# Last layer norm and experts joined in one block, with the weights fetched earlier and first layers between the norm's steps

## The diff under test

`layer_norm`, `expert_norm` and `experts` are replaced by one function with one block, `ffn`. The weights w1 and three of the four w2 lie in the space of `X`, which now spans 128 partitions, and ScalarE's queue fetches them at the start of `attention`; the fourth w2 (`w2_last`) follows in `ffn` on SyncE's queue. The norm's steps are written anew: centre, square and scale are one operation over both halves each; mean and variance have one bank of PSUM each (in `psE`); DVE's order is scale(n), centre(n+2), ScalarE's invert(n), square(n+2), POOL's add_squares(n), add_halves(n+2). After mean(2) and variance(1), TensorE's list has `hidden(0)`, whose six head products each have up to one mean and one variance behind them; then `hidden(1)`, the logits (now in `psE`), `hidden(2)`, and from `outputs(0)` on `hidden(u + 2)` ahead of `outputs(u)`, across images too, with three buffers of `hid`. ScalarE evicts unit 0 and 1 after the last inversion, then takes the gates' exponential, then evicts the rest, without a loop. The normed chunks are laid out chunk by chunk, with a semaphore each. The ranking uses six operations on 4 x 4 comparisons with masks that POOL builds.

```diff
+W2_HELD = 3
+WEIGHT_DMAS = 3 * EXPERTS + W2_HELD
...
+                for e in range(EXPERTS):
+                    act.dma_start(s.w1_head[:, e, :], w.w1[e, 0:128, :]).then_inc(s.weights_in, 16)
+                    tail = w.w1[e, 128:D, :].rearrange("p (j o h) -> p j o h", o=2, h=128)
+                    for o in range(2):
+                        act.dma_start(s.w1_tail[TAIL * o:TAIL * o + TAIL, e, :, :], tail[:, :, o, :]).then_inc(s.weights_in, 16)
+                for e in range(W2_HELD):
+                    act.dma_start(s.w2[:, e, :, :], w.w2[e].rearrange("(t p) d -> p t d", p=128)).then_inc(s.weights_in, 16)
                 half_of(0, 0, 0, None)
...
-def expert_norm(nc, w, s):
...
-        def sync(sp):
-            for e in range(EXPERTS):
-                sp.dma_start(s.w1_head[:, e, :], w.w1[e, 0:128, :]).then_inc(weights_in[0], 16)
...
-                sp.dma_start(s.w2[:, e, :, :], w.w2[e].rearrange("(t p) d -> p t d", p=128)).then_inc(weights_in[0], 16)
-            sp.dma_start(s.b1_rows[:], w.b1.rearrange("e (t p) -> (e t) p", p=128)).then_inc(weights_in[1], 16)
...
-            for b in range(NB):
-                sp.wait_ge(normed, 2 * (b + 1))
-                sp.dma_start(s.z_head[0:HC, b, :], s.Z[:, b, 0, :]).then_inc(moved, 16)
...
-    layer_norm(nc, s, s.Y, s.Z, "lf_", after)
...
+def ffn(nc, w, s):
...
+        NORMS, HIDS, AHEAD = 4, 3, 2
+        Z = sb("Zf", [HC, NB, 2, L])
+        z_head = sb("z_head", [128, NB, L])
+        z_tail = sb("z_tail", [128, NB, L])
+        room = sb("norm_work_f", [128, NORMS, 2, CH])
+        work = room[0:HC, :, :, :]
+        logit_t = room[:, 0, :, :]
+        res = room[0:HC, 1:3, :, :]
+        w2_last = sb("w2_last", [128, HT, D])
...
-        hid = sb("hid", [128, 2, HT, CH])
+        hid = sb("hid", [128, HIDS, HT, CH])
...
+                sp.dma_start(b1_rows[:], w.b1.rearrange("e (t p) -> (e t) p", p=128)).then_inc(b1_in, 16)
+                for n in range(STEPS):
+                    b, cs = n // 2, slice(CH * (n % 2), CH * (n % 2) + CH)
+                    sp.wait_ge(normed, n + 1)
+                    sp.dma_start(z_head[0:HC, b, cs], Z[:, b, 0, cs]).then_inc(moved[n], 16)
+                    sp.dma_start(z_head[HC:128, b, cs], Z[0:128 - HC, b, 1, cs]).then_inc(moved[n], 16)
+                    for o in range(2):
+                        sp.dma_start(z_tail[TAIL * o:TAIL * o + TAIL, b, cs], Z[128 - HC:HC, b, 1, cs]).then_inc(moved[n], 16)
+                    if n == 0:
+                        sp.wait_ge(cleared, 2)
+                        sp.dma_start(gate_w[:, :, 0:EXPERTS], w.gatew.rearrange("(f p) e -> p f e", p=HC)).then_inc(gate_in, 16)
+                        for j in range(4):
+                            sp.dma_start(gate_b[32 * j:32 * j + EXPERTS, :], w.gateb.rearrange("(e o) -> e o", o=1)
+                                         ).then_inc(gate_in, 16)
+                    if n == 1:
+                        sp.dma_start(b2[:], w.b2.rearrange("(o e) d -> o e d", o=1).broadcast_to([128, EXPERTS, D])
+                                     ).then_inc(b2_in, 16)
+                    if n == 2:
+                        sp.dma_start(w2_last[:], w.w2[EXPERTS - 1].rearrange("(t p) d -> p t d", p=128)).then_inc(w2_in, 16)
...
+            @block.gpsimd
+            def _(pool):
+                def add_halves(n):
+                    if n >= NORMS:
+                        pool.wait_ge(normed, n - NORMS + 1)
+                    y = part(s.Y, n)
+                    pool.tensor_tensor(work[:, n % NORMS, 0, :], y[:, 0, :], y[:, 1, :], ALU.add).then_inc(both_ready, 1)
+
+                def add_squares(n):
+                    pool.wait_ge(squared, n + 1)
+                    q = work[:, n % NORMS, :, :]
+                    pool.tensor_tensor(q[:, 0, :], q[:, 0, :], q[:, 1, :], ALU.add).then_inc(sq_ready, 1)
+
+                add_halves(0)
+                add_halves(1)
+                pool.memset(gate_w[:], 0.0).then_inc(cleared, 1)
+                pool.memset(gate_b[:], 0.0).then_inc(cleared, 1)
+                for n in range(STEPS):
+                    add_squares(n)
+                    if n + 2 < STEPS:
+                        add_halves(n + 2)
+                pool.memset(upper[:], 1.0).then_inc(masks, 1)
+                pool.wait_ge(masks, 1)
+                pool.affine_select(out=upper[:], in_=upper[:], compare_op=ALU.is_ge, fill=0.0, base=-1,
+                                   pattern=[[-1, EXPERTS], [1, EXPERTS]], channel_multiplier=0).then_inc(masks, 1)
+                for e in range(EXPERTS):
+                    pool.memset(above[:, e:e + 1], float(EXPERTS - 1 - e)).then_inc(masks, 1)
...
             @block.tensor
             def _(pe):
                 pe.sem_inc(h_done, HT - 1 + START)
-                pe.sem_inc(e_ready, CT + START)
+                pe.sem_inc(e_ready, START)
...
+                def mean(n):
+                    pe.wait_ge(both_ready, n + 1)
+                    if n:
+                        pe.wait_ge(centred, n)
+                    pe.matmul(psE[0:HC, 0, :], s.average[:], work[:, n % NORMS, 0, :], start=True, stop=True).then_inc(mean_ready, 1)
+
+                def variance(n):
+                    pe.wait_ge(sq_ready, n + 1)
+                    if n:
+                        pe.wait_ge(log_ready, n)
+                    pe.matmul(psE[0:HC, 1, :], s.average[:], work[:, n % NORMS, 0, :], start=True, stop=True).then_inc(var_ready, 1)
+
+                def norm_piece(i):
+
+                    if i % 2 == 0 and i // 2 + 3 < STEPS:
+                        mean(i // 2 + 3)
+                    elif i % 2:
+                        variance(i // 2 + 2)
+
+                def hidden(u):
+                    b, c, e = unit(u)
+                    if e == 0:
+                        pe.wait_ge(moved[2 * b + c], 4 * 16)
+                    for i, t in enumerate(TURN):
+                        pe.wait_ge(h_done, u * HT + i + START)
+                        if t == 0:
+                            pe.wait_ge(summed, 1 + max(0, (u - AHEAD) // EXPERTS))
+                        pe.matmul(psH[:, t, :], s.w1_head[:, e, 128 * t:128 * t + 128],
+                                  z_head[:, b, CH * c:CH * c + CH], start=True, stop=False)
+                        if u == 0:
+                            norm_piece(2 * i)
+                            norm_piece(2 * i + 1)
...
+                mean(0)
+                pe.wait_ge(b1_in, 16)
+                pe.transpose(psH[:, 1, 0:EXPERTS * HT], b1_rows[:], s.ident[0:EXPERTS * HT, 0:EXPERTS * HT]).then_inc(b1_turned, 1)
+                mean(1)
+                variance(0)
+                mean(2)
+                variance(1)
+                pe.wait_ge(s.weights_in, WEIGHT_DMAS * 16)
+                pe.wait_ge(b1_turned, 2)
+                hidden(0)
+                hidden(1)
+                pe.wait_ge(normed, STEPS)
...
+                pe.wait_ge(w2_in, 16)
+                hidden(2)
                 pe.wait_ge(gates_ready, 1)
+                for u in range(UNITS_F):
+                    if 0 < u < UNITS_F - AHEAD:
+                        hidden(u + AHEAD)
+                    outputs(u)
+                    if unit(u)[2] == EXPERTS - 1:
+                        turn_back(u)
             @block.scalar
             def _(act):
+                def square(n):
+                    act.wait_ge(centred, n + 1)
+                    nc.scalar.activation(work[:, n % NORMS, :, :], part(Z, n), ACT.Square).then_inc(squared, 1)
+
+                def evict(u):
+                    e = unit(u)[2]
+                    if u >= HIDS:
+                        act.wait_ge(e_ready, (u - HIDS + 1) * CT + START)
+                    for i, t in enumerate(TURN):
+                        act.wait_ge(h_ready, u * HT + (i + 1))
+                        nc.scalar.activation(hid[:, u % HIDS, t, :], psH[:, t, :], ACT.Gelu,
+                                             bias=b1[:, HT * e + t:HT * e + t + 1]).then_inc(h_done, 1)
+
+                def invert(n):
+                    act.wait_ge(var_ready, n + 1)
+                    d = work[:, n % NORMS, 1, :]
+                    nc.scalar.activation(d, psE[0:HC, 1, :], ACT.Ln, bias=s.eps5[0:HC, :]).then_inc(log_ready, 1)
+                    act.wait_ge(log_ready, n + 1)
+                    nc.scalar.activation(d, d, ACT.Exp, scale=-0.5).then_inc(dev_ready, 1)
+
+                nc.scalar.preload_act_table_set("natural_log_exp_and_others")
+                square(0)
+                square(1)
+                for n in range(STEPS):
+                    invert(n)
+                    if n + 2 < STEPS:
+                        square(n + 2)
+                act.wait_ge(b1_turned, 2)
+                evict(0)
+                evict(1)
                 act.wait_ge(own, 2)
+                nc.scalar.preload_act_table_set("natural_log_exp_and_others")
                 nc.scalar.activation(pr[:], pr[:], ACT.Exp).then_inc(exp_ready, 1)
```

(61 more changed lines are left out.)

244 lines of the change are left out of this document (54 added, 190 removed).

## The computation

```python
z = (t - mean(t)) / sqrt(var(t) + 1e-5)                      # over the 192 channels
probs = softmax(z @ gate_w + gate_b)                         # 4 experts
masked = probs where among the 2 largest, else 0
masked = masked / (sum(masked) + 1e-9)
h = gelu(z @ w1[e] + b1[e])                                  # 192 -> 768, each expert e
y = h @ w2[e] + b2[e]                                        # 768 -> 192
t = t + sum over e of masked[e] * y
```

## Where the time went without the edit

| | |
|---|---|
| median of three runs | 2836.12 us |
| the profiled execution | 2837.92 us, span 2836.1 us |
| TensorE busy | 2257.4 us (80%) |
| DVE, ACT, POOL busy | 2102.7, 1333.2, 1409.1 us |
| mean granted TensorE clock | 0.839 of 2.4 GHz |

### One profiled run, no edit

The page is one execution under the profiler, slowest core; times in us unless marked ns, Lnnn a source line. Parts: engine busy times, 40 slices in busy tenths (PEclk is TensorE's granted clock), DMA queues, the critical chain, the costliest instruction groups (busy, mean ns, idle before and its releaser), DMA issues. The chain is left out here.

```text
span 2836.1 us, 33002 instructions
## 1 busy us (share of the span) xinstructions
PE 2257.4 (80%) x8796; PEld 805.2 (28%) x8796; DVE 2102.7 (74%) x2852; ACT 1333.2 (47%) x1870; POOL 1409.1 (50%) x726
## 2 busy tenths in 40 slices
PE   3666656666675766666688899999999879999999
PEld 1111101111110110111143133232332237667766
DVE  4999999999999999999775887787878542212212
ACT  3454444445444453544564277676767532222221
POOL 3999999999999899999755000000000210000000
PEclk9577777777667676777887799999999879999999
DMA  4444444544454454444436013113213420000000
GB/s 117 170 151 173 163 151 154 182 160 144 170 167 152 148 182 148 153 173 163 141 88 146 1 25 46 25 25 41 31 25 46 92 63 6 6 6 6 6 6 12
DMA packets 101851, 274.03 MB, mean 97 GB/s; under 512 B 17089, under 2 KB 32007, under 8 KB 101639
## 3 DMA queue, kind: packets, MB, share of 16 engines
q1 hardware_dynamic: 97600, 271.89, 33.2%
q10 hardware_dynamic: 4078, 0.19, 0.1%
HBM read 226.55 MB, written 41.22 MB: 94 GB/s over the span
## 5 line engine op out<-in xcount | busy, mean ns | idle before, releaser
L694 POOL TENSOR_TENSOR hs<-hs,c_rep 128x1024 f32<-128x1024 f32 x384 | 897.6, 2355 | 84.0 <-DVE hs L790 53.4
L480 PE MATMUL psU<-b_stack,b_sel 96*128 96x512 bf16 x640 | 309.0, 495 | 458.8 <-DVE hs L790 456.2
L1736 DVE TENSOR_REDUCE mx<-ps 128x1 f32<-128x512 f32 x864 | 539.4, 685 | 101.6 <-PE ps L1575 96.3
L1711 ACT ACTIVATE P<-ps 128x512 f32<-128x512 f32 x768 | 417.7, 599 | 233.0 <-PE ps L1587 208.9
L740 DVE TENSOR_TENSOR psU<-psU,dtu_rep 128x512 f32<-128x512 f32 x640 | 431.4, 679 | 32.2 <-PE psU L480 15.1
L609 ACT ACTIVATE decay<-dt_rep,a_neg 128x1024 f32<-128x1024 f32 x320 | 360.8, 1140 | 165.6 <-DVE hs L790 142.5
L448 PE MATMUL psY<-hs,state_sel 128*32 128x512 f32 x1572 | 424.7, 901 | 5.3 <-ACT du L586 3.6
L790 DVE TENSOR_TENSOR_SCAN hs<-decay,hs,psU 128x512 f32<-128x512 f32 x320 | 408.0, 1275 | 2.3
L790 DVE TENSOR_TENSOR_SCAN hs<-decay,psU 128x512 f32<-128x512 f32 x320 | 388.2, 1213 | 0.0
L1575 PE MATMUL ps<-ks,qs 96*128 96x512 bf16 x864 | 344.2, 402 | 18.4 <-PEq L1563 7.8
L480 PEld LDWEIGHTS psU<-b_stack,b_sel 96*128 96x128 bf16 x640 | 62.8, 100 | 983.4 <-DVE hs L790 879.4
(11 more groups left out here) (235 smaller groups left out, 2361.2 us busy)
## 6 DMA issues: line engine op xcount, KB each, us to landing
c_rep<-bc_rows SPq DMA_DIRECT2D x132, 512.0 KB, 4.7
dt_rep<-dt_rows SPq DMA_DIRECT2D x99, 512.0 KB, 4.6
dtu_rep<-dt_rows SPq DMA_DIRECT2D x99, 512.0 KB, 6.3
b_rep<-bc_rows SPq DMA_DIRECT2D x33, 512.0 KB, 6.3
dt_rows<-dt SPq DMA_DIRECT2D x33, 384.0 KB, 3.3
dt_rows<-soft SPq DMA_DIRECT2D x33, 384.0 KB, 3.4
qs<-qk_parts SPq DMA_DIRECT2D x90, 128.0 KB, 6.2
ks<-qk_parts SPq DMA_DIRECT2D x90, 128.0 KB, 6.7
```

What stands on the lines that cost most here:

```text
L480: pe.matmul(psU[:, q % UR, :], s.b_sel[:, r, nq, :], b_stack[:, p, CH * pos:CH * pos + CH], start=True, stop=True).then_inc(b_spread, 1)
L694: pool.tensor_tensor(h, h, c_rep[:, nq, :], ALU.mult).then_inc(hc_ready, 1)
L1711: nc.scalar.activation(P[:, kt % 2, head, :], ps2[:, bank, :], ACT.Exp).then_inc(exp_done, 1)
L1736: v.reduce_max(mx[:, slot, u:u + 1], ps1[:, (slot * MAXES + u) % R, :], AX.X).then_inc(max_done, 1)
```

## A guess before measuring

TensorE bounds the kernel, its waits lying in the stretch before the experts; 9.4 us gained up to outputs(0) plus 1.8 in steady state make 11.2, giving a median of 2825 us, own range 2822 to 2828, full range 2820 to 2833.

## On the chip

Change in run time: -0.37%.

The changed kernel takes 2827.61 us (median of seven runs, 2825.27 to 2832.06); the kernel before, in seven runs on the same chip, 2838.62 us. The ratio is 0.9963, with a 95% interval of 0.9951 to 0.9975: faster by 0.25 to 0.49%. The profiled execution took 2828.06 us with a span of 2826.3 us, 9.8 us less than before.

A forecast was written before the change was run, and what follows sets the result against it.

The forecast's parts named there:

- z chunk: Copy of normed chunk 0 before hidden(0): 5.5 us from first issue to TensorE's restart, between 4.7 and 6.6.
- VectorE's late start: At outputs(0): VectorE's gates and first b2 sums come late and pace the tiles; TensorE loses about 0.8 us once.
- Start of the block: Last block up to scale(0): block starts at 2249.9 us, centre(0) at 2252.4, scale(0) at 2258.6.
- GpSimd against scale(0): First norm chunk: POOL's add_halves(3), starting at 2258.4, holds up scale(0), which ends at 2260.8 instead of 2259.8.
- Rival (a): Norm ring: POOL goes first each turn, scale(2), (3), (4) lose 1.2 us each; 2829 us, chance 0.28.
- Rival (c): Norm: ring slack, z lands after 4.7 us, scale(0) not blocked, clock rises; 2821 us, chance 0.08.
- Weights: Fifteen weight DMAs moved to ScalarE's queue in attention: worth nothing by itself, free while one issue takes under 3.1 us.
- Rival (d): Attention's start: ScalarE's queue issues weight loads slowly, at 5 us each 28 us are lost; 2853 us, chance 0.05.
- Gelu table and first eviction: After the last inversion: table load of 1.28 us, 1.3 with handover; first eviction ends at 2297.1, then hidden(1) begins.
- Clock: TensorE at half clock in hidden(0)'s tails: 2.0 us booked, bounds 0 and 4.9 with a second fall at logit_t's gap.
- Rival (b): Half clock through hidden(0) and again in hidden(2), TensorE pacing the ring at 5.1 us; 2829.5 us, chance 0.14.
- Steady state: Experts' image boundaries: no Gelu table reload saves 0.68 us three times, 2.0 less 0.2, so 1.8 us.

The follow-up runs named there:

- open_ring: Changed kernel with centre(n+2) moved ahead of scale(n) in VectorE's list; 2824.41 us, ratio 0.9953 to the kernel before, block time 566.02 us.
- pool_waits: Changed kernel, but GpSimd's addition for chunk 3 waits for the end of scale(0); 2825.35 us, ratio 0.9957 to the kernel before.
- w_late: Changed kernel with all 15 weight loads back on SyncE's queue at the last block's start; 2831.12 us, ratio 0.998 to the kernel before.
- best: Changed kernel plus centre(n+2) before scale(n), two more means and variances ahead of hidden(0), one-element Gelu after the last inversion; 2816.3 us, ratio 0.9935.
- h3_first: Changed kernel with hidden(3) ahead of outputs(0) on TensorE; 2825.47 us, ratio 0.9951 to the kernel before, block time 573.04 us.
- best_h3: `best` with hidden(3) also ahead of outputs(0) on TensorE; 2816.03 us, ratio 0.992 to the kernel before, block time 558.20 us.
- reload: Changed kernel with a one-element exponential before the first eviction of images 1, 2 and 3, forcing Gelu table loads; 2825.83 us, block time 571.34 us.
- norm_first: Changed kernel with all means and variances ahead of hidden(0) on TensorE; 2828.52 us, ratio 0.9971 to the kernel before, block time 575.69 us.

## Looking back

### Why the prediction was right, and where it was not

The time held: 2825 us against 2827.61, inside the forecast's own range of 2822 to 2828, with the sign expected at 0.72. It was not right in every step, and that 11.2 and 11.22 agree so closely is partly luck, as the misses below cancel: against the forecast the start of the block lost 0.9 us and the z chunk gave 0.9 back, the clock cost about 1 us less at the tails than was booked there, and VectorE's late start 0.6 more. The points of the forecast, counted from its block start of 2249.9 us, against the trace, counted from 2251.34:

| point | forecast us | measured us |
|---|---|---|
| scale(0) starts | 8.7 | 9.60 |
| first head product | 16.4 | 16.43 |
| centre(3) | 20.1 | 20.18 |
| last inversion ends | 45.1 | 45.20 |
| hidden(1) starts | 47.2 | 48.28 |
| outputs(0) starts, with the 2.0 us booked for the clock | 71.3 | 70.46 |
| hidden(3) starts, with the 0.8 us for VectorE's start | 80.1 | 79.93 |

- **What bounds it.** Held. TensorE's wait for the first z chunk, then a ring of VectorE and ScalarE, then TensorE alone. The ring's period, 4.7 us from a sum of single operations, was measured as 4.71 (2271.52 to 2290.36 in four turns), and `open_ring` shows that it was the pace.
- **Start of the block.** The step "centre(0) to scale(0)" was 0.9 us short: it priced TensorE's products at the 1.13 us of the earlier trace rows, and variance(0) took 2.04 at half clock (0.58 is the mean of that stretch).
- **GpSimd against scale(0).** Held, with the size (2.20 against 2.2), and `pool_waits` took it away. Rival (a), GpSimd first in each turn, did not happen: in the ring scale is 0.04 us ahead and the addition pays, beside the path. The prediction drew on "SBUF — State Buffer" in the Trainium skill (Who interferes with whom): the two exclude each other for the whole instruction, by issue order. The trace agrees in both orders, 2.20 instead of 1.22 us for VectorE, 2.32 instead of 1.26 for GpSimd.
- **z chunk.** The term was mis-sized: 5.5 us taken, 2267.77 - 2263.17 = 4.6 measured, just under the lower bound of 4.7. It cancelled the 0.9 us of the start, so that centre(3) came out right because two errors cancelled. Rival (c) had this landing, 4.7 us, and a clock that rises; its unblocked scale(0) did not come.
- **Weights.** "The move is worth nothing by itself" failed. On SyncE's queue in the new order the fetch costs 4.1 us at the first head product and 3.24 in the block time (`w_late`). The step looked at whether the weights were hidden; it did not ask what the first z copy, which the new order puts straight behind them, would lose. That the 15 issues would be free on ScalarE held: 0.36 to 1.0 us each, over by 1554.3 us, the first exponential at 1592.12 us. Rival (d) is out.
- **Gelu table and first eviction.** The load took 1.28 us and was on the path, as booked, but began 0.89 us late because hidden(0)'s tails ran at half clock; in `w_late`, with tails at full clock, it stands 0.02 us behind the last inversion. "ScalarE: Activation LUTs" in the Trainium skill (What ACT_TABLE_LOAD costs) would make each switch some 2.66 us. The rows show 1.28 on a busy engine too: the load at 2317.01 stands 0.02 us behind the exponential, and the Gelu of one element in `best` 0.01 us behind its load. So the 1.3 us of the sum hold here, and the page's figure does not.
- **Clock.** The 2.0 us were booked for hidden(0)'s tails. The rows show 0.9 at the block's start and 0.9 at the tails, and no fall at logit_t in this execution; `h3_first` shows that one (1.93 and 6.20 us against 1.09 and 5.32). The sum held, its places did not. Rival (b) had half clock through hidden(0) and a ring of 5.1; refuted.
- **VectorE's late start.** Mis-sized: 0.8 us, against 9.31 - 7.90 = 1.4 in the rows. The chain runs through the ranking; the largest of the ranking's operations, a sum that reads its operand with the last two axes exchanged, took 1.06 us where the estimate had 0.68. `best_h3` against `best` puts the net worth of the stall at 1.06 us.
- **Steady state.** The size held (1.8 forecast; 501.07 - 491.48 - 7.93 = 1.66 measured, from hidden(3)'s start to the end with one first layer less), its cause did not: "ScalarE's loop is unrolled, so the Gelu table isn't reloaded" is not what the saving hangs on, for with the reload put back the loss does not return (`reload`). In the new order, with its third buffer of `hid`, a late eviction is harmless: a second layer of the old image and turn_back now lie between the first layers of the new one, so nobody waits for the first eviction. Before, the next head products stood directly behind it. Whether the unrolled loop alone would have done in the old order was not tried.

Where the gain of 11.2 us sits: 9.56 us lie ahead of hidden(3) and 1.66 behind it. Of the first part the interleaving of heads and norm carries some 3.4 us with the clock's part in them (`norm_first`) and the early fetch 3.2 (`w_late`). (The two were measured each by itself and need not add up.) The rest was not taken apart: merged operations, no barrier between norm and experts, and the gates beside hidden(2).

### What to carry to other kernels

When engines take turns in fixed orders, add up the loop that their orders close, and ask which instruction in it feeds the next turn and which only leaves: here swapping those two took 4.5 us off the norm and, with a mean moved out from behind a product that waits for a DMA, doubled the change's gain. A fetch that is hidden in the old order is not thereby free in the new one; look at which transfer now stands behind it. And a cause for a small gain is cheap to test by putting the cost back: the reload cost nothing.

### What was not expected of the hardware

Which engine paid for the meeting of GpSimd and VectorE turned on who started first, by 0.13 us in one place and 0.04 in the others, and the one behind took 1.0 us more. The copies of a z chunk, 64 to 192 KB each, took twice as long to land when they were issued 0.6 us behind the weights (4.5 to 5.0 us against 2.1 to 2.5). TensorE's granted clock went from 0.99 to 0.66 and on to 1.00 inside a loop whose work was the same in each turn; three extra products in its longest wait, all at full level, did not keep the following mean from running at half level.
